# Two-layer graph attention kernel: column tiles and paired loads in the front, four row buffers, a reordered node stage, and a reordered drain of the first edge pass

**Profiler page.** One profiled execution on the slowest core, in us unless ns is written; L12 is line 12 of the kernel. 1 busy time (PEld: TensorE's weight loads), 2 busy tenths in 40 slices (PEclk: granted clock), 3 DMA queues, 4 the chain that ended last, 5 costly groups with the idle time before them and its releaser, 6 DMA issues. The chain is left out here.

```text
span 3062.2 us, 48898 instructions
## 1 busy us (share of the span) xinstructions
PE 2386.8 (78%) x11946; PEld 1866.9 (61%) x11946; DVE 2359.1 (77%) x5829; ACT 1376.1 (45%) x4189; POOL 1850.5 (60%) x1957
## 2 busy tenths in 40 slices
PE   4888699999999999998589856777777667667654
PEld 2566577777777777776445445666666566656643
DVE  7444799999999999999678747777677677777768
ACT  1433255555555555555157553333343344333306
POOL 1000777777777777774700077777777777777374
PEclk9889799999999999998789978888888898898765
DMA  5277777777777777774201143333333333333131
GB/s 116 58 202 210 206 204 204 206 203 206 205 202 207 203 205 205 202 206 115 76 17 33 49 100 80 84 85 85 85 84 84 85 85 82 80 78 85 28 64 42
DMA packets 253628, 387.13 MB, mean 126 GB/s; under 512 B 70853, under 2 KB 168881, under 8 KB 249642
## 3 DMA queue, kind: packets, MB, share of 16 engines
q0 software_dynamic: 86432, 239.62, 30.3%
q1 hardware_dynamic: 132662, 130.96, 16.8%
q10 hardware_dynamic: 34260, 13.43, 1.8%
HBM read 342.88 MB, written 40.92 MB: 125 GB/s over the span
## 5 line engine op out<-in xcount | busy, mean ns | idle before, releaser
L1866 POOL DMA_INDIRECT pair<-d_table,pair x884 | 840.7, 951 | 507.5 <-issue 253.2
L1094 POOL DMA_INDIRECT pair<-d_table,index x884 | 841.9, 952 | 276.2 <-issue 253.5
L2033 PE MATMUL e_p_x<-pair,iden 128*128 128x264 f32 x884 | 338.0, 470 | 316.0 <-issue 240.3
L1302 PE MATMUL e_p_x<-big,e_oht 128*128 x1768 | 455.7, 380 | 0.0
L1991 ACT COPY pair<-e_p_r 122x264 f32<-122x264 f32 x442 | 165.5, 375 | 635.6 <-PE e_p_r L2060 632.2
L1894 DVE SCALAR_TENSOR_TENSOR e_prod<-e_p_x,e_att 128x512 f32<-128x512 f32 x221 | 152.8, 691 | 298.4 <-PE e_p_x L2035 263.9
L2033 PEld LDWEIGHTS e_p_x<-pair,iden 128*128 128x128 f32 x884 | 156.5, 220 | 349.4 <-issue 307.0
L1302 PEld LDWEIGHTS e_p_x<-big,e_oht 128*128 128x128 f32 x1768 | 337.5, 191 | 46.4
L2035 PEld LDWEIGHTS e_p_x<-big,e_oht 128*128 128x128 f32 x1768 | 329.5, 231 | 45.0
L2035 PE MATMUL e_p_x<-big,e_oht 128*128 x1768 | 329.7, 318 | 0.0
L1292 PE MATMUL e_p_t<-e_wbd,e_feat 128*128 128x512 f32 x442 | 240.7, 626 | 92.4 <-DVE pair L1146 59.5
(11 more groups left out here) (366 smaller groups left out, 4197.2 us busy)
## 6 DMA issues: line engine op xcount, KB each, us to landing
e_node<-d_node SPq DMA_DIRECT2D x28, 960.0 KB
e_node<-d_node SPq DMA_DIRECT2D x111, 240.0 KB
d_table<-tab_kmv SPq DMA_DIRECT2D x54, 360.0 KB, 3.5
pair<-d_table,index POOLq DMA_INDIRECT x884
pair<-d_table,pair POOLq DMA_INDIRECT x884
e_feat<-in_edge_attr ACTq DMA_DIRECT2D x442, 16.0 KB
e_feat<-in_edge_attr SPq DMA_DIRECT2D x442, 16.0 KB
e_gate<-d_gate SPq DMA_DIRECT2D x84, 64.5 KB
```

Source lines behind the costliest of these rows:

```text
L1094: nc.gpsimd.indirect_dma_start(rows[:, c % RQ0 * QS + t, 0:3 * D], None, k.d_table0, bass.IndirectOffsetOnAxis(ap=k.index0[:, c * QS + t:c ...
L1302: last = M(x[:, t, :], oht[c % 3][:, t * P:(t + 1) * P], qm[:, bass.ds(of[t], 1), :], start=False, stop=True, skip_group_check=True)
L1866: nc.gpsimd.indirect_dma_start(rows[:, r, :], None, k.d_table1, bass.IndirectOffsetOnAxis(ap=index1[:, c * QS + t:c * QS + t + 1], axis=0))\
L2033: M(x[:, 2 * h:2 * h + 2, 0:W], k.iden[:, :], rows[:, r + 2 * h:r + 2 * h + 2, :], start=True, stop=False)
```

**Old kernel.**

- median of three runs: 3068.35 us (3066.28 to 3072.29)
- profiled execution: 3064.15 us, span 3062.2 us
- granted clock of TensorE, mean: 0.895
- busy share of the span: PE 78%, DVE 77%, ACT 45%, POOL 60%
- instructions: 48898

**Computes.**

```
decay_raw = tanh(relu(dec_in @ Wd1 + bd1) @ Wd2 + bd2)     # dec_in: edge weight, edge type; 64 hidden, 8 heads
decay = exp(decay_scale[None, :] * decay_raw)
Q, K, V = x @ Wq, x @ Wk, x @ Wv
m = _proj(_expmap(x, c), c)                                # x times a factor of its norm: tanh, tan
...
euclid = sum(q_dst * k_src) / 4 * decay                    # q_dst = Q[dst] + rel_q[type], k_src likewise
hyp = -hyp_beta * norm(m[src] - m[dst]) * decay
logits = alpha * euclid + (1 - alpha) * hyp
attn = softmax of logits over the edges of one destination
agg = segment_sum(v_src * attn[..., None], dst)
```

**Patch.** It has these parts. (a) `w2` becomes two slices of 32 columns, and each of the four quarters of a group goes to its own column tile of TensorE (32 output rows). Which tile of a group is which quarter changes, and with it how `feat` is filled. (b) A load brings the data of two groups, with as many DMAs as one group had; the ring holds PT = 3 of them. (c) The table rows have KT = 4 buffers, cut from `pair`. (d) The blocks begin at group 24 and are spread over 30 turns, two of them (MORE) behind the last group; the edge transposes come at group 21. (e) The part of `norms` behind its wait becomes `tangents`, run after `edge_rows`, and the sines move from group 12 to group 21. (f) The accumulator is cleared behind block 8 in `front` and no longer in `edges0`. (g) In the drain of `edges0` the additions are put between other instructions.

```diff
-    PER = 2
-    FROM = NGR - NBP // PER
-    XT, FT = 6, 4
+    NPR = math.ceil(NGR / 2)
+    FROM, MORE = 24, 2
+    XT, FT, PT, KT = 6, 4, 3, 4
...
-    w2 = cut([P, 8, P])
+    w2 = cut([P, 2, 32])
...
-    feat = [cut([RB + 5, QS * P]) for u in range(FT)]
+    feat = [cut([RB + 5, 2 * QS * P]) for u in range(PT)]
...
-    kmv = [sb(f"kmv{u}", [BN, 2, 3, D]) for u in range(2)]
+    kmv = [cut([BN, 2 * 3 * D]).rearrange("p (y a d) -> p y a d", y=2, a=3) for u in range(KT)]
...
-        return range((j - FROM) * PER, (j - FROM) * PER + PER) if j >= FROM else ()
+        slots = NGR + MORE - FROM
+        return range((j - FROM) * NBP // slots, (j - FROM + 1) * NBP // slots) if j >= FROM else ()
+
+    def group_of(b):
+        return next(j for j in range(FROM, NGR + MORE) if b in blocks(j))
+
+    def loads(J):
+        t0 = J * 2 * TG
+        if t0 + 2 * TG <= T:
+            return [(p, None, 2 * QS) for p in range(2)]
+        return [(p, a, math.ceil((T - t0 - 2 * p - a) / 4)) for p in range(2) for a in range(2) if t0 + 2 * p + a < T]
...
-            while stored < C - 1 and stored * (P // TG) + 12 <= FROM + b // PER:
+            while stored < C - 1 and stored * (P // TG) + 12 <= group_of(b):
...
+        for p in range(2):
             for a in range(2):
-                s = 8 * a + t
-                v.did(V.tensor_copy(w2[a * HID:(a + 1) * HID, t, s * H0:(s + 1) * H0], wd2[a * HID:(a + 1) * HID, :]))
+                s = 2 * p + a
+                v.did(V.tensor_copy(w2[a * HID:(a + 1) * HID, p, s * H0:(s + 1) * H0], wd2[a * HID:(a + 1) * HID, :]))
...
+
+    def tangents(dve, v):
+        V = nc.vector
         dve.wait_ge(fract, 1)
...
-            u = b % 2
+            u = b % KT
             V.tensor_scalar(qm[0:BN, b, D:2 * D], xall[:, b, :], n["sneg"][:, b:b + 1], None, ALU.mult)
-            if b >= 2:
-                dve.wait_ge(row_out[u], 16 * (b // 2))
+            if b >= KT:
+                dve.wait_ge(row_out[u], 16 * (b // KT))
             V.tensor_scalar(kmv[u][:, :, 1, :], xall[:, b:b + 1, :].broadcast_to([BN, 2, D]), n["s"][:, b:b + 1], None, ALU.mult)
             dve.wait_ge(projected, b + 1)
-            kv = pkv[u][0:BN, 0:2 * D].rearrange("p (a d) -> p a d", a=2)
+            kv = pkv[b % 2][0:BN, 0:2 * D].rearrange("p (a d) -> p a d", a=2)
...
+            if b == 8:
+                V.memset(k.acc0, 0.0)
...
-        def load(j):
...
-                    act.dma_start(feat[u][a:a + RB + 1:RB, :].bitcast(I32), io["meta"][t0:t0 + TG // 2, 4 * P:5 * P]).then_inc(feat_in[u], 16)
-                    act.dma_start(feat[u][2 + a:3 + a + RB:RB, :], k.d_typet[t0:t0 + TG // 2, :]).then_inc(feat_in[u], 16)
+        def load(J):
+            u, t0 = J % PT, J * 2 * TG
+            if J >= PT:
+                act.wait_ge(hidden, 2 * (J - PT) + 2)
+            for p, a, w in loads(J):
+                o = p * RB
+                if a is None:
+                    act.dma_start(feat[u][o:o + 2, :].bitcast(I32), io["meta"][t0:t0 + 2 * TG, 4 * P:5 * P]
+                                  .rearrange("(i f) e -> f i e", f=4)[2 * p:2 * p + 2, :, :]).then_inc(feat_in[u], 16)
+                    act.dma_start(feat[u][o + 2:o + 4, :], k.d_typet[t0:t0 + 2 * TG, :]
+                                  .rearrange("(i f) e -> f i e", f=4)[2 * p:2 * p + 2, :, :]).then_inc(feat_in[u], 16)
...
-        for j in range(NGR):
-            if j >= 1 and j - 1 + FT < NGR:
-                load(j - 1 + FT)
+        for j in range(NGR + MORE):
+            if j >= 2 and j % 2 == 0 and j // 2 - 1 + PT < NPR:
+                load(j // 2 - 1 + PT)
...
+            if 1 <= j <= NGR:
                 store(j - 1)
+            if j >= NGR:
+                continue
...
-            if j == 12:
+            if j == FROM - 3:
                 act.wait_ge(toact, 2)
...
-        store(NGR - 1)
...
+            J = j // 2
+            u, c = J % PT, j % 2 * QS * P
+            if j % 2 == 0:
+                pe.wait_ge(feat_in[u], 64 * (J // PT) + 32 * len(loads(J)))
...
-        for j in range(NGR):
+        for j in range(NGR + MORE):
             if j == FROM - 3:
                 edges(pe)
...
-            for t in range(8):
-                p, q = t // QS, t % QS
-                last = M(p_d[j % 2][:, 0:P], w2[:, t, :], hid[j % 2][p][:, q * P:(q + 1) * P], start=(t == 0), stop=(t == 7))
+            for p in range(2):
+                for q in range(QS):
+                    last = M(p_d[j % 2][32 * q:32 * q + 32, 0:P], w2[:, p, :], hid[j % 2][p][:, q * P:(q + 1) * P],
+                             start=(p == 0), stop=(p == 1), tile_position=(0, 32 * q))
...
+                tab["tangents"](dve, v)
...
-                v.did(V.memset(acc, 0.0))
...
+                        add(1)
...
+                        if live(i, c + 2):
+                            transposed_onehot(i, c + 2)
+                        add(2)
+
+                    def onehot():
...
+                    def shared():
...
+                    if maxing:
+                        dve.wait_ge(turned, group(i, m1, 1, 1))
+                    if live(i, w) and (live(i, c) or not (leveling or maxing)):
+                        onehot()
+                        if not live(i, c):
+                            add(1)
+                            shared()
+                            add(2)
...
+                    if live(i, c) and live(i, w):
+                        shared()
...
+                    if not live(i, c) and (leveling or maxing):
+                        add(1)
+                    if live(i, c):
+                        add(3)
...
+                    if not live(i, c):
+                        if live(i, w) and (leveling or maxing):
+                            onehot()
+                            add(2)
+                            shared()
+                        elif not live(i, w):
+                            add(1)
+                            add(2)
+                        add(3)
...
```

More of the change, by code:

```diff
@@ L633, in tables0 @@
     vec, toact, fract, prepared, spread_w = (sem(m) for m in ("vec", "toact", "fract", "prepared", "spread_w"))
-    feat_in = [sem(f"feat_in{u}") for u in range(FT)]
+    feat_in = [sem(f"feat_in{u}") for u in range(PT)]
     x_in = [sem(f"x_in{u}") for u in range(XT)]
@@ L686, in on_sync @@
             stored += 1
+        for u in range(KT):
+            sp.wait_ge(row_out[u], 16 * ((NBP + KT - 1 - u) // KT))
         for u in range(2):
-            sp.wait_ge(row_out[u], 16 * (NBP // 2))
             sp.wait_ge(step_out[u], 16 * ((C + 1 - u) // 2))
@@ L692, in first_gpsimd @@
     def first_gpsimd(pl):
-        for u in range(FT):
+        for u in range(PT):
             nc.gpsimd.memset(feat[u], 1.0).then_inc(prepared, 1)
@@ L819, in store @@
                 .then_inc(decay_out[j % FT], 16)
-        act.wait_ge(prepared, FT)
+        act.wait_ge(prepared, PT)
         act.wait_ge(typet_out, 16 * 5)
-        for j in range(FT):
-            load(j)
+        for J in range(min(PT, NPR)):
+            load(J)
         hidden_layer(0)
-        for j in range(NGR):
-            if j >= 1 and j - 1 + FT < NGR:
-                load(j - 1 + FT)
+        for j in range(NGR + MORE):
+            if j >= 2 and j % 2 == 0 and j // 2 - 1 + PT < NPR:
+                load(j // 2 - 1 + PT)
             if j + 1 < NGR:
@@ L860, in hidden_layer @@
         def hidden_layer(j):
-            u = j % FT
-            parts = 4 if (j + 1) * TG <= T else 2 * sum(T - j * TG > t for t in range(0, TG, QS))
-            pe.wait_ge(feat_in[u], 64 * (j // FT) + 16 * parts)
+            J = j // 2
+            u, c = J % PT, j % 2 * QS * P
+            if j % 2 == 0:
+                pe.wait_ge(feat_in[u], 64 * (J // PT) + 32 * len(loads(J)))
             if j >= 1:
@@ L866, in hidden_layer @@
             for p in range(2):
-                last = M(p_h[p][:, :], k.wd1[p * RB:p * RB + 5, :], feat[u][p * RB:p * RB + 5, :], start=True, stop=True, tile_position=(p * RB, 0))
+                last = M(p_h[p][:, :], k.wd1[p * RB:p * RB + 5, :], feat[u][p * RB:p * RB + 5, c:c + QS * P], start=True, stop=True, tile_position=(p * RB, 0))
             last.then_inc(hidden, 1)
@@ L891, in on_tensor @@
                 pe.wait_ge(tanh, j - 1)
-            for t in range(8):
-                p, q = t // QS, t % QS
-                last = M(p_d[j % 2][:, 0:P], w2[:, t, :], hid[j % 2][p][:, q * P:(q + 1) * P], start=(t == 0), stop=(t == 7))
+            for p in range(2):
+                for q in range(QS):
+                    last = M(p_d[j % 2][32 * q:32 * q + 32, 0:P], w2[:, p, :], hid[j % 2][p][:, q * P:(q + 1) * P],
+                             start=(p == 0), stop=(p == 1), tile_position=(0, 32 * q))
             last.then_inc(raw, 1)
-    return dict(early=early, weights=weights, sync=on_sync, first_gpsimd=first_gpsimd, gpsimd=on_gpsimd, first_vector=first_vector, norms=norms, scales=scales,
```

(1 more changed line is left out.)

45 lines of the change are left out of this document (13 added, 32 removed).

**Outcome.** The edit saved 1.5% of the run time.

| | before | the change |
|---|---|---|
| median of four runs each, one chip | 3070.32 us (3066.28 to 3073.11) | 3021.03 us (3018.49 to 3021.77) |
| profiled execution | 3064.15 us | 3021.77 us, span 3020.0 us |
| ratio | | 0.9852, 95% interval 0.9836 to 0.9868 |

The change is faster by 49 us, against 52 forecast for the first median. In a later group with more runs the ratio was 0.9891 (0.9874 to 0.9907), 31 us (experiment 9). So the size of the gain is not as sharp as the first interval says.

What follows compares the result with a forecast made beforehand. The front, to 310.3 us, holds up everything behind it. Gains of 27.8 + 17.4 + 4.1 + 2.5 = 51.8 us take 3064.15 to 3012.3; the median's 4.2 us more gives 3016 us, range 2998 to 3042.

Steps and rivals of the forecast that it cites:

- (1) w2 setup: Start of the front: four copies instead of sixteen, first loads 2.3 us earlier, first hidden layer at 32.4 us.
- (2) Paired loads: Preparation: four load issues serve two groups, so the pace falls from 3.58 to 3.2 us a group.
- (3) Column tiles: TensorE's product with w2: eight matmuls, four side by side, take 0.9 instead of 2.05 us.
- column tiles don't overlap: Rival, chance 0.15: preparation pace 3.5 us, node stage 136 us, gain 28 us, so 3040 us.
- (4) Transposes: End of preparation: one group less and tangents moved, edge transposes at 116.4 instead of 141.1 us.
- of the 27.6 us excess I keep 17: Preparation beyond its steady turns: 17 us remain through earlier loading and later table loads, bounds 10 and 27.
- (5) First block: End of the gap: barrier at 123.6 us, xT lands 11.1 us later; first block at 135, 27.8 us earlier.
- (6) Node stage: 54 blocks in 30 turns of about 3.8 us: 118 us, gain 17.4 us, bounds 108 and 136.
- slow rival: Node stage: TensorE falls to its lower clock, 6.8 us a turn, 194 us, so 3093 us; chance 0.04.
- (7) Tail: Store, gather and store of decays behind the last group: 8 instead of 12.1 us, bounds 4 and 12.
- (8): Start of the first pass: moving the memset away gives nothing, since VectorE still waited 3.16 us for node rows.
- (9) Drain: End of the first pass: other instructions between additions save 2.5 us, bounds 0 and 4.

Runs made afterwards that it cites:

- experiment 9: The change itself, unaltered, run again in a later group beside three other kernels: 3029.14 us, ratio 0.9891 to the kernel before.
- experiment 5: The change with paired loads undone, eight DMAs for a pair of groups instead of four, ring and look-ahead kept: 3045.84 us, ratio 0.9928.
- experiment 3: The change with tangents ahead of the edge rows again and the sines back at group 12: 3033.42 us, ratio 0.9907.
- experiment 1: The change with column tiles undone, w2 again eight slices of 128 columns: 3032.88 us, ratio 0.9906.
- experiment 7: The change with the accumulator cleared at the start of the first pass again, not behind block 8: 3014.73 us, ratio 0.9833.
- experiment 4: The change with the old spread: blocks from group 25, two in each of 27 turns, transposes at group 22: 3014.57 us, ratio 0.984.
- experiment 2: The change with three extra 128x128 matmuls behind each p_d product of groups 0 to 20: 3041.19 us, ratio 0.9924.
- experiment 8: The change with extra matmuls: 40 behind group 2, 20 behind group 10, three behind each of groups 11 to 20: 3036.99 us, single run.

**Why the prediction was right, and which of its terms were not.**

The forecast of 3016 us is 5 us under the median, and what it counted on came in this trace: an earlier first block, and a shorter node stage, tail and drain. But that it came so close is in part luck. Three terms were wrong by more than 5 us (transposes 9.0 us too late, gap 6.2 too short, node stage 6.7 too short), and of these the first hid the second. The sum was 51.8 us, and the span of the traces moved 42.2: 2.8 more at the first block, and less in the node stage (6.7), the tail (1.9), the drain (1.6) and the pass itself (2.5, forecast as nothing). The medians moved 49 us in the first group and 31 in that of experiment 9.

**(1) w2 setup.** First hidden layer at 32.0, forecast 32.4. Right.

**(2) Paired loads** gave the preparation a part of its gain: of 31.0 us, 9.0 go when they are undone (experiment 5). The other 22 came with one group less, fewer waits for loads, later sines and cheaper issues; of these only the sines were undone by themselves (2.7 us, experiment 3). The pace was 3.35 us, forecast 3.2 as a mix of 2.99 and 3.47: the clock was never mixed but low throughout, and an issue mostly took 0.3 instead of 0.52 us, so that every turn, and not every other, took the 3.36 us worked out for the slow price.

**(3) Column tiles.** "I take 0.9 us": 0.65 at the upper level and 1.08 at the lower. That they overlap was right, the lower bound of 0.5 nearly reached. What failed is that their gain in the preparation was counted at all: experiment 1 has the same length without them, because the clock went with them. The rival "column tiles don't overlap" priced this undoing at 3040 us; it measured ratio 0.9906 beside 0.9852 and 0.9891 of the change. Its interval (0.9877 to 0.9935) overlaps that of the second, so a gain of the tiles over the whole kernel is not beyond doubt.

**(4) Transposes** at 107.4, forecast 116.4. The step that failed is "of the 27.6 us excess I keep 17": 21 turns of 3.35 are 70.4 us, which leaves 5. Before, TensorE waited 6.06 and 5.41 us for loads in this stretch; now one wait of 2.18 us remains, at 67.38. That the look-ahead of six groups did this is likely and was not tested by itself. By experiment 3 the sine's table loads were only 2.7 us of it.

**(5) First block** at 132.2, forecast 135, by two errors of opposite sign: transposes 9 us early, the gap 24.8 instead of 18.6. The barrier came 12.8 us behind the start of the transposes, not 7.2. "VectorE's codes still don't decide" was true for the transposes and wrong for the barrier, which waited for the joins to be written and read back (experiment 3). The xT loads cost 11.6 us from first issue to use, as forecast.

**(6) Node stage** 124.7 to its last row, forecast 118: gain 10.7 instead of 17.4, and none in experiment 9 (134.0 us from first to last block, against 132.0 before). "About 3.8 a turn" took the clock as in the earlier trace rows. The slow rival had the mechanism right, but took the lower level for lasting; it came in spells, and a turn at it took 5.9 us, not 6.8. "2 us for the memset": the stop alone was 4.1 us, and one hidden layer behind it was at the lower level (two in experiment 9); experiment 7 was 7.9 us shorter without it, of which the spread of the stage may be a part. The spread over 30 turns was taken as smoothing; all five short turns inside the stage were followed by a fall, at 154.8, 183.2, 202.7, 220.0 and 243.5 us, and experiment 4, without them, was 7.0 us shorter in the stage, though that is less than the spread of the change. My line for being wrong, a clock under 0.8 there, was crossed (0.75), with the time still in the range.

**(7) Tail** 9.9, forecast 8. **(8)** Nothing at the start of the pass: right (25.3 us to the first key product, 25.6 before). **(9) Drain** 2.5 forecast, 0.65 to 0.86 measured. From one-hot to one-hot, a plain step behind a plain one takes 2.68 instead of 3.12 to 3.18 us, which is the 0.5 that was worked out. But in the steps that level the logits and take their maximum the one-hot now stands behind that work, and the distances are 4.54 and 4.09 instead of 3.69 and 3.90 us, with 2.22 instead of 2.93 behind them. Four steps in a row with both kinds take 13.53 us instead of 13.64 (timeline of VectorE, the change):

```profile
1405.56 0.29 DVE L1208 TENSOR_TENSOR e_far<-heads,e_dist 128x128 f32<-128x128 f32 x1 [0.48 <-ACT e_dist L1305]
...
1406.66 0.66 DVE L1184 TENSOR_TENSOR e_oh<-e_p_le,code 128x488 f32<-128x488 f32 x1
```

The pass itself, whose order did not change, was 2.5 us longer in this trace and 0.6 in experiment 9.

**What to carry to other kernels.**

When a full-width product of TensorE is made cheaper, its clock may take the gain back; look at the duration of an unchanged matmul beside the one that was made cheaper. In such a stage look at what stands ahead of each fall of the clock: here short turns and waits. A long instruction on another engine costs its own time and can cost slow turns behind it. One trace of such a stage is not its time: the same program gave 122.5 and 134.0 us.

**What the runs showed of the hardware.**

Eight matmuls in four column tiles of 32 take 0.64 us in float32 against 2.05 for the same eight at full width, 3.2 times less. The Trainium skill (TensorE: Matmul & The Clock Gate, Part 3, "Measured speedup vs the span model") has 2.38 times for three column tiles of 32, with 512 columns to a matmul; no run here has three.

TensorE stayed at the lower level while busy 98.5 of 99.7 us (experiment 2), rose during 10.19 us of full-width matmuls and fell within three light turns (experiment 8), and was up in 19 of 22 turns with full-width p_d products at the same 3.18 us of work a turn (experiment 1). Why it did not rise in experiment 2 stays open. The extra matmuls there are the same as in experiment 8's stretch, so it is not their kind; no run varies their number or what stands between them. The Trainium skill (the same page, Part 1, "HAM oscillation") says that waits between short runs of matmuls bring the lower rate back. That agrees with the stops of 4.46 us in experiment 9 and 6.62 us in experiment 4, with k and v products of 0.59 us ahead and 1.06 behind. In the first trace of the change the clock had fallen before the stop.

The issue of a load with 512 B pieces mostly took 0.24 to 0.31 us in the preparation, against 0.47 to 0.55 before. In experiment 5, with half as many pieces an issue, it was mostly 0.24 to 0.41 too. So it seems that the new order of tiles and of rows in `feat` made issues cheaper, not the pairing; this was seen and not tested by itself. In the node stage (150 to 240 us) two thirds of the same loads took 0.26 to 0.37 us and the others 0.54 to 1.27; why is not shown.
